# First tile's products ahead of the gate's columns, last group closed by halves, 123 rows per expert row set

## What was changed

Three independent edits. (1) Tile 0's high and low transposed parts (`xt_high(0)`, `xt_low(0)`) and the low parts of wq and wk are computed ahead of the gate's preparation on ACT and DVE; PE's single wait is taken apart: the query products wait for wq and wk alone, the key products for four high parts (the PSUM tiles are then free), the wx products for all. (2) The last group's closing operations on DVE, and its scatters on POOL, go by two halves of two row sets each. (3) T3 goes from 124 to 123, so a w1 product has 492 columns in place of 496 and all partition-wise operations of stage 3 have 123 partitions; the base slots (multiples of 128*123) are held as fp32 in place of bf16, so one product of `positions` is an fp32 one.

```diff
-    T3 = 124
+    T3 = -(-CAP // 16)
...
-        base_b = sb("base_b", [1, J * E], BF16)
+        base_f = sb("base_f", [1, J * E])
...
                 act.wait_ge(s_const1, 1)
                 xn_high(0, 0)
+                xt_high(0)
...
                 stats(0, 0, 0)
                 norm(0, 0)
                 xn_low(0, 0)
+                xt_low(0)
+                for n, (hi, lo) in enumerate(((wq_hi, wq_lo), (wk_hi, wk_lo))):
+                    dve.wait_ge(s_wsplit, n + 1)
+                    nc.vector.tensor_tensor(lo[:, :, :], psR[n][:, :].rearrange("p (c o) -> p c o", c=KC),
+                                            hi[:, :, :].bitcast(F32), ALU.subtract).then_inc(s_wsplit_lo, 1)
...
-                for n, (hi, lo) in enumerate(((wq_hi, wq_lo), (wk_hi, wk_lo))):
-                    dve.wait_ge(s_wsplit, n + 1)
-                    nc.vector.tensor_tensor(lo[:, :, :], psR[n][:, :].rearrange("p (c o) -> p c o", c=KC),
-                                            hi[:, :, :].bitcast(F32), ALU.subtract).then_inc(s_wsplit_lo, 1)
...
-                pe.wait_ge(s_wsplit, 5)
-                pe.wait_ge(s_wsplit_lo, 3)
...
+                    if first:
+                        pe.wait_ge(s_wsplit, 2)
+                        pe.wait_ge(s_wsplit_lo, 2)
                     (query products)
+                    if first:
+                        pe.wait_ge(s_wsplit, 4)
                     (key products)
+                    if first:
+                        pe.wait_ge(s_wsplit, 5)
+                        pe.wait_ge(s_wsplit_lo, 3)
                     (wx products)
...
-                    nc.tensor.matmul(pos_at, ones_b[0:1, :], base_b[0:1, :], start=True, stop=False)
+                    nc.tensor.matmul(pos_at, ones_f[0:1, 0:T], base_f[0:1, :], start=True, stop=False)
...
-                scatter(NG, 1, NG // 2 - 1)
+                pool.wait_ge(sc[1], 16 * J * (NG // 2 - 1))
+                nc.gpsimd.tensor_copy(to_i[:, 1, :], row_at[:, J * (NG - 1):J * NG]).then_inc(s_to, 1)
+                pool.wait_ge(s_to, NG)
+                for pair in range(2):
+                    pool.wait_ge(s_o_ready, NG + pair)
+                    passed(pool, s_pool_passed)
+                    for j in range(2 * pair, 2 * pair + 2):
+                        pool.indirect_dma_start(out=out, in_=o_sb[:, 1, j, :], in_offset=None,
+                                                out_offset=bass.IndirectOffsetOnAxis(ap=to_i[:, 1, j:j + 1], axis=0),
+                                                bounds_check=N - 1, oob_is_err=False).then_inc(sc[1], 16)
...
-                limits(NG)
-                finite(NG)
-                keep_finite(NG)
-                sums(NG, 1, ST - 1, NG // 2 - 1)
+                (limits, finite, keep_finite and sums, each on half of the four row sets,
+                 first for sets 0 and 1, then for sets 2 and 3)
```

More of the change, by code:

```diff
@@ L332, in _ @@
                                allow_small_or_imprecise_dtypes=True)
-                nc.gpsimd.iota(base_b[:, :], [[0, J], [P * T3, E]], base=0, channel_multiplier=0,
+                nc.gpsimd.iota(base_f[:, :], [[0, J], [P * T3, E]], base=0, channel_multiplier=0,
                                allow_small_or_imprecise_dtypes=True)
@@ L348, in xn_high, with xt_high @@
                     act.activation(xn_hi[:, par, :, 0:D], xn[:, :, :], ACT.Copy).then_inc(s_xnhi_ready, 1)
+                def xt_high(s):
+                    act.wait_ge(s_t_done, s + 1)
+                    for c in range(KC):
+                        act.activation(xt_hi[:, c, :], psT[c][:, 0:TS], ACT.Copy).then_inc(s_hit_done, 1)
                 act.wait_ge(s_const1, 1)
                 xn_high(0, 0)
+                xt_high(0)
                 for n, o in enumerate((wq_hi, wk_hi, wv_t, wp_t)):
@@ L364, in step @@
                 def step(s, par, h, last):
-                    act.wait_ge(s_t_done, s + 1)
-                    for c in range(KC):
-                        act.activation(xt_hi[:, c, :], psT[c][:, 0:TS], ACT.Copy).then_inc(s_hit_done, 1)
+                    if not (isinstance(s, int) and s == 0):
+                        xt_high(s)
                     for c in range(KC):
@@ L442, in _, with xt_low @@
                   .then_inc(s_prep, 1)
+                def xt_low(s):
+                    for c in range(KC):
+                        dve.wait_ge(s_hit_done, KC * s + c + 1)
+                        nc.vector.tensor_tensor(xt_lo[:, c, :], psT[c][:, 0:TS], xt_hi[:, c, :].bitcast(F32),
+                                                ALU.subtract).then_inc(s_lot_done, 1)
                 stats(0, 0, 0)
@@ L485, in step @@
                 def step(s, par, h, last):
[L486 to L489, removed]
                     if not (isinstance(s, int) and s == 0):
+                        xt_low(s)
                         x_logits(s - 1, 1 - par)
@@ L1644, in _ @@
                 with_bias(NG, 1, E - 1)
-                limits(NG)
-                finite(NG)
-                keep_finite(NG)
-                sums(NG, 1, ST - 1, NG // 2 - 1)
+                dve.wait_ge(sc[1], 16 * J * (NG // 2 - 1))
+                for pair in range(2):
+                    half = slice(2 * pair, 2 * pair + 2)
+                    dve.wait_ge(s_ys_done, 2 * (NG - 1) + pair + 1)
+                    nc.vector.tensor_scalar(top[:, half, :], ys[:, half, :], 1e4, 1e4, ALU.is_ge, ALU.mult)\
+                      .then_inc(s_limits_done, 1)
+                    nc.vector.tensor_scalar(bottom[:, half, :], ys[:, half, :], -1e4, 1e4, ALU.is_le, ALU.mult)\
+                      .then_inc(s_limits_done, 1)
+                    nc.vector.tensor_scalar(fin[:, half, :], ys[:, half, :], 0.0, 0.0, ALU.mult, ALU.is_equal)\
+                      .then_inc(s_fin_done, 1)
+                    dve.wait_ge(s_limits_done, 2 * (NG + pair))
+                    dve.wait_ge(s_o_ready, NG - 1)
+                    nc.vector.tensor_tensor(yc[:, half, :], top[:, half, :], bottom[:, half, :], ALU.subtract)\
+                      .then_inc(s_yz_done, 1)
+                    dve.wait_ge(s_yz_done, NG + pair)
+                    dve.wait_ge(s_fin_done, NG + pair)
+                    passed(dve, s_dve_passed)
+                    nc.vector.copy_predicated(yc[:, half, :], fin[:, half, :], ys[:, half, :]).then_inc(s_yp_done, 1)
+                    dve.wait_ge(s_yp_done, NG + pair)
+                    nc.vector.tensor_tensor(o_sb[:, 1, half, :], yc[:, half, :], xr[:, ST - 1, half, :], ALU.add)\
+                      .then_inc(s_o_ready, 1)
             @block.tensor
```

## What the kernel has to compute

```python
xn = _layernorm(x, axis=-1)
x = x + gnn(xn, edge_index, gnn_weight, attn_l, attn_r) + mix(xn, Wq, Wkv, Wproj, bproj)
x = x + ffn(_layernorm(x, axis=-1), gate_w, gate_b, w1, b1, w2, b2)

# mix: q = elu(x Wq') + 1, k = elu(x Wk') + 1, v = x Wv'; 8 heads
#      out = (q (k' v)) / max(q . sum k, 1e-6), projected by Wproj
# ffn: C = ceil(1.25 * 12500 / 8) = 1954
probs = jax.nn.softmax(x @ gate_w + gate_b); idx = argmax(probs); prb = probs[idx]
pos = (cumsum(one_hot(idx)) * one_hot(idx)).sum(-1) - 1; kept = pos < C
buf = zeros(E, C, D).at[idx, pos].set(x, mode='drop')
y = (relu(buf @ w1 + b1) @ w2 + b2)[idx, pos] * (prb * kept)
y = nan_to_num(y, nan=0.0, posinf=10000.0, neginf=-10000.0)
```

## Baseline

| | |
|---|---|
| time, median of 3 | 1525.21 us (1522.84 to 1526.11) |
| the profiled execution's own time | 1526.74 us |
| its span | 1524.9 us |
| PE busy | 1423.9 us (93%) |
| DVE busy | 1130.4 us (74%) |
| ACT busy | 898.3 us (59%) |
| POOL busy | 688.5 us (45%) |

### One profiled run, no edit

How to read it: one execution, slowest core, us unless ns; L and a number is a source line. 1 busy time by engine, 2 the same in 40 slices (tenths; PEclk the granted TensorE clock), 3 DMA queues, 4 the chain that set the end, 5 groups by cost and what they waited for, 6 DMA issues and landing times. The chain is left out here.

```text
span 1524.9 us, 30441 instructions
## 1 busy us (share of the span) xinstructions
PE 1423.9 (93%) x9008; PEld 1277.2 (84%) x9008; DVE 1130.4 (74%) x2907; ACT 898.3 (59%) x2016; POOL 688.5 (45%) x606
## 2 busy tenths in 40 slices
PE   5999999998699999999389999999999999999995
PEld 4999999997587887787279999999999999999994
DVE  5888888884389888888446777777687686777764
ACT  2555554453166666666366757667676666767662
POOL 1200000002468778777233545655545545555533
PEclk8999999997599899999689999999999999999997
DMA  3434334332244445447221201214113131222000
GB/s 85 88 74 87 83 76 87 87 74 67 56 121 122 118 120 124 124 124 169 61 71 28 77 16 40 76 40 103 37 38 91 45 95 41 53 58 53 7 16 19
DMA packets 131394, 112.47 MB, mean 74 GB/s; under 512 B 69328, under 2 KB 117137, under 8 KB 131196
## 3 DMA queue, kind: packets, MB, share of 16 engines
q1 hardware_dynamic: 78456, 72.83, 19.3%
q0 software_dynamic: 52864, 38.82, 11.4%
HBM read 76.17 MB, written 43.85 MB: 79 GB/s over the span
## 5 line engine op out<-in xcount | busy, mean ns | idle before, releaser
L1416 POOL DMA_INDIRECT out<-q_all,to_i x128 | 176.9, 1382 | 322.7 <-issue 288.0
L1618 DVE TENSOR_TENSOR h_lo<-q_all,h_hi 128x496 fp32r<-128x496 f32 x256 | 173.4, 677 | 198.0 <-PE psY L1679 84.3
L1494 ACT ACTIVATE h_hi<-psH,b_sb 128x496 fp32r<-128x496 f32 x256 | 172.4, 673 | 228.8 <-PE psH L1702 212.5
L1679 PE MATMUL psY<-w_hi,h_hi 128*124 128x256 f32 x1024 | 289.4, 283 | 0.0
L1679 PE MATMUL psY<-w_hi,h_lo 128*124 128x256 f32 x1024 | 287.3, 281 | 0.0
L1679 PE MATMUL psY<-w_lo,h_hi 128*124 128x256 f32 x1024 | 287.0, 280 | 0.0
L1679 PEld LDWEIGHTS psY<-w_lo,h_hi 128*124 128x124 f32 x1024 | 189.1, 185 | 8.9
L1679 PEld LDWEIGHTS psY<-w_hi,h_hi 128*124 128x124 f32 x1024 | 189.1, 185 | 8.0
L1403 POOL DMA_INDIRECT q_all<-out,from_i x112 | 167.8, 1499 | 55.5 <-issue 55.5
L1679 PEld LDWEIGHTS psY<-w_hi,h_lo 128*124 128x124 f32 x1024 | 189.3, 185 | 0.0
L1496 ACT ACTIVATE q_all<-psH,b_sb 128x496 f32<-128x496 f32 x256 | 170.6, 666 | 0.0
(11 more groups left out here) (241 smaller groups left out, 3239.4 us busy)
## 6 DMA issues: line engine op xcount, KB each, us to landing
x_sb<-in_x SPq DMA_DIRECT2D x50, 448.0 KB
q_all<-in_L_ffn_w SPq DMA_DIRECT2D x16, 1024.0 KB, 7.8
graph_table<-tab_sb SPq DMA_DIRECT2D x25, 511.0 KB
out<-xd SPq DMA_DIRECT2D x25, 448.0 KB
x_sb<-in_x SPq DMA_DIRECT2D x50, 52.0 KB
out<-q_all,to_i POOLq DMA_INDIRECT x128, 4.1
q_all<-out,from_i POOLq DMA_INDIRECT x112, 4.7
gl<-alpha_l_table,idx POOLq DMA_INDIRECT x100
```

What stands on the lines that cost most here:

```text
L1416: pool.indirect_dma_start(out=out, in_=o_sb[:, par, j, :], in_offset=None, out_offset=bass.IndirectOffsetOnAxis(ap=to_i[:, par, j:j + 1], ...
L1494: act.activation(h_hi[:, f % 4, :], psH[f % 2][:, 0:TS3], ACT.Relu, bias=b1_sb[:, bass.ds(e * NF + f, 1)]).then_inc(s_hhi_ready, 1)
L1618: nc.vector.tensor_tensor(h_lo[:, f % 4, :], hf[:, f % 4, :], h_hi[:, f % 4, :].bitcast(F32), ALU.subtract).then_inc(s_hlo_ready, 1)
L1679: ins = nc.tensor.matmul(psY[par][j // 2][0:T3, (j % 2) * D:(j % 2 + 1) * D], hh[:, f % 4, j * T3:(j + 1) * T3], w[:, f, :], start=f == 0 ...
```

## On the chip

New time over old: 1.0017, so close to no change.

| | before | after |
|---|---|---|
| time, median of 42 runs each | 1524.89 us (1521.91 to 1528.52) | 1528.37 us (1522.66 to 1530.30) |
| ratio, 95% interval | | 1.0017 (1.0011 to 1.0023) |
| span of the profiled execution | 1524.9 us | 1528.8 us |
| PE busy | 1423.9 us | 1435.5 us |

The account below looks back on a forecast made before the run. PE was taken to set the pace in all three stages, with a short DVE, ACT and POOL chain at the end. 4.6 + 3.0 + 3.3 - 2.0 = 8.9 us faster gave 1516.3 us, range 1513.3 to 1519.3.

Parts of the forecast that it names:

- the earlier start: Stage 1, tile 0: PE's idle 4.59 us before the query products goes, and stage 1 carries on the whole 4.6 us saved.
- fewer columns: Stage 3: four columns of 496 less saves 1.8 ns on each of 1536 products; with the transposes, 3.0 us saved.
- closing the last group by halves: End: first pair ready near 1511.5 us, so POOL's eight scatters follow one another, 3.3 us saved.
- the fp32 product of the base slots: Stage 2: fp32 in place of bf16 adds 0.06 to 0.1 us, 25 times, costing 2 us.
- dearer loads and copies at w2: Stage 3: unaligned 123-value slices add 5 ns on 3072 w2 products, 15 us, time 1530 us; chance of slower 0.03.
- The premise: Stage 2: PE limits this stage too, so the base product's extra time, 25 times, lengthens it by 2 us.

## Review

### Why the prediction was wrong

It forecast 8.9 us faster: 4.6 from the earlier start, 3.0 from fewer columns, 3.3 from closing the last group by halves, less 2.0 for the fp32 product of the base slots. The kernel became 3.5 us slower by the medians. With the start and the closing alone (124 rows, bf16 slots) it took 1517.13 us, 7.6 us faster than before, where 7.9 was forecast for these two. So nearly the whole miss lies in the third edit: forecast at 1.0 us faster, it made the kernel 11.2 us slower (1517.13 to 1528.37). In the traces of these two kernels 9.3 us of the difference are in stage 2 (318.03 and 327.34 us), 3.6 us behind it and 0.8 us ahead of it; both spans are of single executions. The sign of every term was right; three sizes were wrong, one cost was missing, and dearer loads and copies at w2, the way in which it said slower might come, are not seen: a w2 product's mean is 280 to 283 ns with either row count.

**The main cause: the fp32 base product in stage 2.** With the base slots as fp32 and nothing else changed, the kernel before goes from 1524.73 to 1532.80 us. With them as two bf16 products in the changed kernel, it goes from 1528.37 to 1522.73 us. The prediction said "0.06 to 0.1 us more, 25 times, costs 2 us, as PE limits this stage too". Both halves failed.

The price came from a misread line of the trace: the small fp32 products of the gate's preparation, "x8, 1.89 us", were taken as eight. The kernel issues them in two nested loops of two, so they are four, and each is recorded as two instructions, as the base product is (x2). One took about 0.47 us at the low clock, an estimated 0.24 at the full one, and not 0.12. Measured in stage 2 at the full clock, the fp32 product takes 0.30 us until the next product starts, the bf16 one 0.12, and a step of stage 2 (from one tile's base product to the next) in which PE never waits takes 13.65 us in place of 13.48: 0.17 us more, which would be 4.1 us over 24 steps.

The premise failed too: PE did not limit the stage in all of its steps, and a step does not simply grow by what is added. In 9 of its 24 steps before, PE ran at the full granted clock and waited for DVE twice, and they took 11.8 to 13.2 us; in nearly all others it never waited, its clock went down to 0.50 during the mix products (16 products with the attention weights, the longest group of a step), which then took about 5.5 us for 3.81, and most of these steps took 13.48. With the fp32 product no step up to 715 us ran its mix products at the full clock. Stage 2 became 6.0 us longer (321.32 to 327.34 us): 6.1 us in the eight steps that changed from the one kind to the other, 2.6 us in fourteen that kept their kind, less 2.7 in two long ones that became shorter. So 2.6 us are plainly the product's own time. The other 3.4 came with steps that changed their kind, that is with the course of the clock; at most 1.4 of them (eight times 0.17) can be the product's own time as well.

The executions of the changed kernel show how much may hang on the clock without any edit. Ten had a mean granted clock of 0.950 to 0.956 and took 1522.66 to 1524.96 us; the other 34 (the two that were profiled are counted in) had 0.938 to 0.942 and took 1526.70 to 1530.58 us. No trace of one of the ten was taken, so it is not shown that stage 2 makes the difference. All six executions of the kernel before with the fp32 product had 0.939. The Trainium skill, page TensorE: Matmul & The Clock Gate, Part 1, says that the clock has two levels and that the level is set by how busy PE has been recently. The trace agrees on the levels, 1.00 and 0.50. On the second part it does not, if busy is what the profile calls busy: the clock fell in the steps in which PE never waited, and stayed up in the nine in which it waited for DVE. What holds the low stretch in place in every step when steps take 13.64 to 13.66 us, and lets it go in some when they take 13.48, no run here isolates. Issuing the product elsewhere in the step was not tried.

**The missing cost: 123 rows make every gather and scatter dearer.** Alone, with the exact base slots as two bf16 products, 123 rows made the kernel before 3.1 us slower (1526.74 for 1523.63), although they save columns. A part is the second small product: stage 2 took 323.99 us for 321.32. From the last base product on, where the row count acts, the traces give 1.9 us more. A gather with nothing beside it takes 1.48 us with 123 rows and 1.37 with 124, and lands later (4.6 to 4.7 us for 4.2, median). In the changed kernel's trace PE waits 16.81 us for the first group's rows in place of 15.40, and then works 0.7 us longer before its first w2 product, more of it at the low clock (0.50).

What the cost goes by: the Trainium skill, page DMA: Bandwidth & Descriptors, "Why a DMA increments its semaphore by 16 and not by 1", says that a transfer is shared by the largest number of engines up to 16 that divides the slowest dimension of both of its access patterns. That dimension is taken here to be the row count, which gives 3 engines for 123, 4 for 124, 14 for 126. The order of the traces agrees: a gather takes 1.48, 1.37 and 1.07 us. The packets fit it too: against 124 rows, 123 rows have 48 more for each of 256 transfers and 126 rows 80 fewer. 16 times a quarter of the share rounded up (41, 31 and 9 rows give 11, 8 and 3) gives these differences to within four packets in 20480. That last formula is a fit to two differences. The three times alone would also suit a cost that falls as the row count grows; no count was run that parts the two, such as 125 or 127.

**Fewer columns: 3.0 us forecast, 0.8 kept.** Six w1 products take 1.33 to 1.34 us where they took 1.34 to 1.36, so the saving was there. But in every run with 123 rows PE waited for ACT's high part of the next w1, 2.4 to 2.7 us in 700 us of stage 3, and never with 124. From first to last w2 product it is 730.41 us for 731.24; in the two runs with 123 rows and two bf16 products it is 729.7. What makes ACT late there is not shown.

**The end: 3.3 us forecast, 0.35 seen.** "POOL's eight scatters follow one another" came true. With 124 rows the closing by halves was worth 2.3 us (16.75 us from the last w2 product's start to the end, 19.09 before). The missing 1.0 us is the time from POOL's index copy to the next scatter, 1.03 us with 123 and with 124 rows, which the prediction left out. With 123 rows the stretch is 18.74 us, 2.0 more: 1.25 us of it are the eight scatters, of 1.40 to 1.85 us in place of 1.31 to 1.45, and 0.3 each the index copy and a later first scatter.

**The start was right.** The idle 4.59 us went, and the query products began 4.57 us earlier. 0.5 us was lost at once, as more of tile 0's products ran at the low clock, and 0.6 at the change of stages in this one profile; with 124 rows stage 2 began 4.26 us earlier. That start and closing together came out at 7.6 us for a forecast 7.9 is in part luck: by the traces they give 4.3 and 2.3 us, 6.6 together, and the last 1.0 is not accounted for.

### What to carry to other kernels

When a size is trimmed, look at what else hangs on its divisors and its bits: 123 for 124 saved four columns, took a bf16 constant's exactness away, and made each gather and scatter dearer. Before a row's time is divided by its count, look in the kernel for how many products the line issues. Where an engine's digits are nines, still look at single steps for waits and for the granted clock before a cost is multiplied by the number of steps; here a step had two lengths, and 0.17 us of work also decided which one. Edits that share nothing are best timed apart: two of these three together were worth 7.6 us.

### What was not expected of the hardware

- An fp32 product of 1 row, 125 columns of weights and 32 moving columns is recorded as two instructions, occupies PE for 0.30 us until the next product starts (bf16: 0.12 to 0.13 where PE did not wait), and makes a step 0.17 us longer.
- The granted clock of a loop may settle on one course for some 20 steps, or not, with 0.17 us of work more or less in 13.5. The same kernel took about 1524 us at a mean clock of 0.950 to 0.956 or about 1528.5 at 0.938 to 0.942.
- Gathers and scatters of single rows of 1 KB cost differently with three nearby row counts: a first gather of stage 3 keeps POOL 1.07 us and lands in 2.8 us with 126 rows, 1.37 and 4.2 us with 124, 1.48 and 4.6 to 4.7 us with 123. This is the order of the largest divisor up to 16.
- With 126 rows the span ends 8.2 us after the last scatter was issued, with 124 rows 2.5 us. The cause is open.
